# Order of the projections, means and variances in the layer norms behind an attention

**Profile.** One profiled execution on the slowest core, in us unless ns is written; L12 is line 12 of the kernel. 1 busy time (PEld: TensorE's weight loads), 2 busy tenths in 40 slices (PEclk: granted clock), 3 DMA queues, 4 the chain that ended last, 5 costly groups with the idle time before them and its releaser, 6 DMA issues. The chain is left out here.

```text
span 1261.0 us, 18081 instructions; the slowest of 8 cores (1244.7 to 1261.0 us)
## 1 busy us (share of the span) xinstructions
PE 1167.6 (93%) x7244; PEld 844.7 (67%) x7244; DVE 528.6 (42%) x1053; ACT 541.2 (43%) x993; POOL 232.2 (18%) x246
## 2 busy tenths in 40 slices
PE   6998999898898998999999998999999999899998
PEld 3545777677656565566666666666678997566887
DVE  4752444124542232455445235553323113652654
ACT  3673555422573453444444433455323333444432
POOL 3301100000320000044444622200001220420000
PEclk9999999999898998999999997998999999987999
DMA  6300000230101005000000012000023800002342
GB/s 188 93 1 13 30 2 1 86 99 2 41 2 56 7 20 152 1 1 1 1 1 1 1 31 103 1 1 1 1 106 111 321 34 1 1 1 78 108 150 76
DMA packets 24182, 60.56 MB, mean 48 GB/s; under 512 B 5768, under 2 KB 15520, under 8 KB 21028
## 3 DMA queue, kind: packets, MB, share of 16 engines
q1 hardware_dynamic: 19844, 37.30, 9.1%
q0 software_dynamic: 4256, 22.11, 5.1%
HBM read 68.05 MB, written 0.28 MB: 54 GB/s over the span
## 5 line engine op out<-in xcount | busy, mean ns | idle before, releaser
L1369 DVE TENSOR_REDUCE a_maxes<-banks 128x1 f32<-128x544 f32 (+4 forms) x148 | 96.0, 676 | 74.3 <-PE banks L784 31.1
L1152 ACT ACTIVATE a_prob<-banks 128x544 f32<-128x544 f32 (+5 forms) x168 | 85.4, 524 | 93.6 <-PE banks L784 55.0
L1003 PE MATMUL banks<-a_qst,a_kst 98*128 98x272 f32 (+14 forms) x400 | 101.1, 343 | 9.4 <-ACT a_qst L1176 4.5
L1003 PEld LDWEIGHTS banks<-a_qst,a_kst 98*128 98x128 f32 (+2 forms) x400 | 66.8, 207 | 44.2 <-issue 24.7
L1152 ACT ACTIVATE w_prob<-banks 128x544 f32<-128x544 f32 (+1 forms) x80 | 49.7, 621 | 79.0 <-PE banks L784 78.0
L1257 POOL TENSOR_TENSOR w_ksum<-w_ksum,w_prob 128x544 f32<-128x544 f32 (+1 forms) x48 | 64.4, 1341 | 44.8 <-ACT w_prob L1152 42.0
L1369 DVE TENSOR_REDUCE w_maxes<-banks 128x1 f32<-128x544 f32 (+1 forms) x80 | 55.2, 722 | 40.9 <-PE banks L955 40.4
L1262 POOL TENSOR_TENSOR a_o<-a_osum,a_inv 128x544 f32<-128x544 f32 (+1 forms) x16 | 19.2, 1201 | 275.3 <-ACT a_inv L1187 275.3
L1030 PE MATMUL banks<-a_prob,a_value 128*32 128x272 f32 (+10 forms) x928 | 67.1, 390 | 2.6 <-DVE a_prob L1394 2.3
L955 PE MATMUL banks<-a_kst,a_qst 96*128 96x272 f32 (+3 forms) x224 | 66.0, 380 | 3.7 <-POOL a_kst L1224 1.0
L784 PE MATMUL banks<-consts 128*128 128x128 bf16 (+4 forms) x352 | 64.0, 228 | 0.0
(11 more groups left out here) (405 smaller groups left out, 2611.5 us busy)
## 6 DMA issues: line engine op xcount, KB each, us to landing
f_w_sb<-in_f_w SPq DMA_DIRECT2D x8, 1024.0 KB, 6.9
f_w<-in_f_w SPq DMA_DIRECT2D x16, 256.0 KB, 9.0
m_w2b<-in_f_w SPq DMA_DIRECT2D x8, 512.0 KB, 4.7
w_qkv_sb<-in_w_qkv SPq DMA_DIRECT2D x2, 1536.0 KB, 14.2
wqkv<-in_a_qkv SPq DMA_DIRECT2D x3, 768.0 KB, 4.8
wo<-in_a_o SPq DMA_DIRECT2D x4, 512.0 KB, 5.7
f_rw_sb<-in_f_rw SPq DMA_DIRECT2D x2, 1024.0 KB, 10.7
f_sw_sb<-in_f_sw SPq DMA_DIRECT2D x3, 512.0 KB, 4.9
```

What stands on the lines that cost most here:

```text
L1003: mm = pe.matmul(ps[:, bank, at:at + v - u], kst2[g % k_bufs][0:k, stack_of(h), a:a + P], qst2[g % 2][0:k, h, u:v], start=not wide and h = ...
L1152: act.activation(dst, src, func, **args)\
L1369: dve.tensor_reduce(maxes[lo:P, t, h:h + k], src, op=ALU.max, axis=axis)\
```

**Old kernel.**

| what | value |
|---|---|
| time, median of 3 runs | 1262.44 us (1260.65 to 1279.84) |
| profiled execution: time / span of its slowest core | 1262.88 / 1261.0 us |
| spans of the eight cores | 1244.7 to 1261.0 us |
| TensorE (PE) busy | 1167.6 us, 93% of the span |
| VectorE (DVE) busy | 528.6 us, 42% |
| ScalarE (ACT) busy | 541.2 us, 43% |
| fillers (line 140) | x239, 62.3 us, mean 384 ns |
| granted TensorE clock, mean of a core | 0.955 to 0.967 |

**Computes.**

```python
def _layernorm(x, axis=-1, eps=1e-05):
    m = jnp.mean(x, axis=axis, keepdims=True)
    v = jnp.var(x, axis=axis, keepdims=True)
    return (x - m) / jnp.sqrt(v + eps)
...
h = _L0_tok_ref(x, ...)                      # attention, residual, norm with gamma and beta
h = jnp.concatenate([h, txt], axis=1)
h = h + _L0_attn_ref(_layernorm(h, axis=-1), ...)
h = h + _L0_ffn_ref(_layernorm(h, axis=-1), ...)
h = h + _L1_attn_ref(_layernorm(h, axis=-1), ...)
h = h + _L1_ffn_ref(_layernorm(h, axis=-1), ...)
h = h + _L2_attn_ref(_layernorm(h, axis=-1), ...)
h = h + _L2_ffn_ref(_layernorm(h, axis=-1), ...)   # holds an attention and two norms of its own
h = h + _L3_attn_ref(_layernorm(h, axis=-1), ...)
h = h + _L3_ffn_ref(_layernorm(h, axis=-1), ...)
```

**Change tried.** In these six norms TensorE now runs all four projections one after the other, then one filler, both means, one filler, both variances, and six fillers as before. The fillers between the parts go from 2 + 4 + 1 to 1 + 1. VectorE adds all four projections before it subtracts the first mean. Norms without a projection are as they were.

```diff
             if project:
                 pe.wait_ge(o_ready.sem, o_ready.whole)
-                projection(0, 0)
-                projection(0, 1)
-                projection(1, 0)
-                keep_busy(pe, env, stat + 2, 2)
+                for i in range(2):
+                    for mc in range(KC):
+                        projection(i, mc)
+                keep_busy(pe, env, stat + 2, 1)
                 mean(0)
-                projection(1, 1)
-                keep_busy(pe, env, stat + 3, 4)
+                mean(1)
+                keep_busy(pe, env, stat + 3, 1)
                 variance(0)
-                mean(1)
-                keep_busy(pe, env, bank, 1)
                 variance(1)
                 keep_busy(pe, env, bank, 6)
...
             if project:
-                for mc in range(KC):
-                    add(0, mc)
-                add(1, 0)
+                for i in range(2):
+                    for mc in range(KC):
+                        add(i, mc)
             for i, (a, b) in enumerate(pieces):
-                if i and project:
-                    add(1, 1)
                 dve.wait_ge(mean_ready, i + 1)
```

**Forecast.** No engine was taken as full in these norms; a chain of short steps sets the end. Gains of 7.2, 3.8 and 1.0 us sum to 12.0 us off 1262.44 us, with no clock loss: 1250.5 us, range 1244 to 1259.

**Outcome.** The kernel now needs 0.68% less time.

| | before | after |
|---|---|---|
| time, median of 11 runs each | 1266.58 us (1260.65 to 1321.22) | 1257.42 us (1249.44 to 1278.3) |
| ratio after / before | | 0.9932, 95% interval 0.9904 to 0.996 |
| profiled execution: span of its slowest core | 1261.0 us | 1253.2 us |
| spans of the eight cores | 1244.7 to 1261.0 us | 1239.0 to 1253.2 us |
| granted clock, mean of a core | 0.955 to 0.967 | 0.947 to 0.959 |

The medians are of all runs, the ratio leaves disturbed runs out. The ratio times the 1262.44 us from which the prediction started is 1253.9 us: 8.6 us faster, with an interval of 5.0 to 12.1 us. 12.0 us were forecast.

The account below looks back on a forecast made before the run.

Parts of the forecast that it names:

- The sum: Six norms with projections: 7.2 us for three, 3.8 us for two, 1.0 us for one; 12.0 us, all on the path.
- the fourth projection delays the first mean: Start of the norm: moving the fourth projection up delays mean(0) by some 0.25 us, to about 245.8 us.
- the second mean follows 0.9 us behind the first: TensorE in the norm: mean(1) at about 246.75 us, where before it started 3.66 us after mean(0).
- the second variance gains 2.4 us: End of the norm's chain: variance(1) could start at 249.5 us behind variance(0), before at 251.87; about 2.4 us gained.
- The estimates of 1.9 us: ln_tok and ln_f2: next matmul waits for VectorE's gamma and beta, VectorE full from first reciprocal root; 1.9 us gained each.
- 1.0 us for the one of half the tokens: ln_f3: two VectorE instructions per add now stand ahead of the first subtraction; 1.0 us gained.
- the three norms put at 2.4 us: ln_f0, ln_f1 and ln_a2: the following fillers and next layer's first matmul start earlier by the same; 7.2 us together.
- a falling clock: Behind each of six norms: fewer fillers, one more low-clock stretch; 14 us, ending at 1264 us; not expected, over 2% slower 0.03.
- The price of the lower clock: Any low-clock stretch: 10 us at a granted clock of 0.77 loses about 2.3 us.

**Why the prediction was right, and where it was off.**

**The main cause.** In these norms the second mean stood in TensorE's order behind the first variance, and that waits for a subtraction and a square of the first half. Taking it out of there shortened the chain: from the first projection to the fillers behind the last variance it took 6.63 us in place of 9.14. With the order changed alone and all fillers kept, the kernel took 1244.0 us in place of 1253.0 us at equal time at the lower clock; with the fillers reduced alone it took 1252.1 us. The whole change took 1240.6 us, 12.4 us less (12.0 to 12.8). About 4 us of these were given back: each core spent 10 us more at the lower of the two clock levels (111.4 against 101.3 us), at 0.43 us of span per us. That leaves 8.1 us, and the measured ratio of 0.9932 is 8.6 us (5.0 to 12.1). The order itself has two parts, the fourth projection moved up and the second mean moved up; they were not run apart, and it is the timeline that gives the gain to the second.

**The sum was 12.0 us, and it held.** It was built from one norm's timeline: the fourth projection delays the first mean by 0.25 us, the second mean follows 0.9 us behind the first, and the second variance gains 2.4 us. The trace after shows the first mean 2.05 in place of 1.81 us behind the first projection, 0.24 us later, and the closing fillers 2.51 us earlier. The estimates of 1.9 us for the norms with gamma and beta and 1.0 us for the one of half the tokens came out at 1.97, 2.07 and 0.96 us. Of the three norms put at 2.4 us, one gained 2.51 us and two 2.05 and 2.07 us: in one the next matmul now waits 0.32 us for VectorE, in the other 0.27 us for the DMA of its weights, issued at the norm's start, a wait that four of the eight cores do not have. The six add to 11.6 us on the core that was read and to 12.1 us on one without that wait, beside the 12.4 us of the runs. The forecast of 1250.5 us stands 3.4 us under the 1253.9 us that the measured ratio gives; the clock took that back, and the range of 1244 to 1259 us was wide enough for it.

**The step that was off was the clock.** The prediction named a falling clock as the strongest way to a slower kernel, priced it at 14 us if each norm had one more stretch at the lower level, and set it to nothing, "since the wait that fillers covered goes with them". That wait did go. But other waits stayed or grew: behind a norm with gamma and beta TensorE is done 2.5 us earlier and VectorE only 2.0 us, so TensorE's idle time rose from 1.24 to 1.69 us in one and from 2.13 to 2.58 us in the other. Behind both, on the core that was read, the clock was low where it had been full, or twice as long (6.8 against 3.4 us); eight matmuls there took 3.65 in place of 2.07 us. The traces of all variants, eight cores each, line up by these idle times, which differ between the cores of a trace by 0.04 us at most:

| traces | idle behind the first norm | cores with a lower clock there | idle behind the norm ahead of the routing | us at the lower clock, 880 to 960 us |
|---|---|---|---|---|
| the change with 11 closing fillers, in two and in six norms | 1.50 us | none of 16 | 0.61 us | 3.4 or 3.5 on all 16 |
| before; before with fewer fillers | 2.13 us | 7 of 16 | 1.24 us | 6.8 or 6.9 on all 16 |
| the new order with all fillers | 2.36 to 2.40 us | 5 of 8 | 1.47 us | 10.2 or 10.3 on six, 3.4 on two |
| the change, twice; the change with no filler in between | 2.58 us | 21 of 24 | 1.69 us | 10.2 to 10.4 on all 24 |

With those two idle times filled in part by ten matmuls that nothing waits for, the kernel had 94.0 us at the lower clock, where the kernel before had 105.8 us on the same chip, and took 0.9824 of its time (0.9743 to 0.9905). So the right term for the clock was +4 us and not 0.

The price of the lower clock was a little high. Ten us at a granted 0.77 are 4.6 us at the lower level; the prediction put their loss at 2.3 us, and at the measured 0.43 it is 2.0 us. The Trainium skill, "TensorE: Matmul & The Clock Gate", section "Terms", puts the penalty at about the throttled time times (1 - K/N), an estimate of 0.5 us per us at half rate. These runs show 0.43 (0.40 to 0.47 over the 31 executions of before): the measured one decides. That the chain runs over other engines for part of the time, where a slower TensorE costs nothing, would explain the difference; it was not tested.

**What stays open.** The change's extra low-clock time was not traced to its last microsecond. The two places account for 5.9 us in the traces, of 10 us in the mean of all executions; the two profiled executions themselves lie 20.7 us apart (120.3 against 99.6 us), so they are no average. Of that, 10.7 us lie in the last layer, where it differs between executions (37 and 33 us in two of the change, 27 us in one of before, 29 us with the fillers alone). Not explained either is why the kernel with no fillers in between, with the same idle times at the two places, has less low-clock time (105.6 us) than the change, or why the new order with all fillers has no more than before (101.5 us).

**What to carry to other kernels.**

On an engine that runs in program order, issue independent work ahead of the first instruction that waits for another engine; fillers that only cover a wait cost next to nothing (taking them out alone gave 0.9 us of 1253) and can hide that useful work stands behind them. When a chain gets shorter, look at where the engine with the clock gate now idles longer and put its fillers there, behind its last needed instruction and ahead of a wait for another engine. Compare clock-gated kernels at equal time at the lower level: the line through the cores showed 12.4 us within 0.4 us, where the ratio of the slowest cores had an interval of 7 us.

**What was not expected of the hardware.**

An idle time of TensorE longer by only 0.45 us (1.24 to 1.69 us) went together with half as much low-clock time again on all eight cores at that place (6.8 to about 10.3 us between 880 and 960 us of the span), and one shorter by 1.08 us (1.69 to 0.61 us) with a third of it (3.4 us, on 16 cores of two runs). That so small a difference of an idle time moves several us was not expected. Nor was it that the number of fillers says so little: in the new order none, two and seven fillers between the parts gave 105.6, 111.4 and 101.5 us at the lower clock.
